# Order of the projections within a step of a self-attention pipeline

## The edit

In each step the bank's other users (y, x, keys, values, own tokens) come first, then the output projection, then the queries' projection. Before, it was queries, output projection, the others. VectorE takes the copies in the same order of the bank's uses, with `oT_rest` ahead of the queries' copy, where it had been behind it.

```diff
@@ book_all
             for u in range(N + STEPS):
                 blk, i = divmod(u, STEPS)
-                if next_q(u):
-                    uses.append(("q",) + next_q(u))
                 if i == Y_BACK and blk:
                     uses.append(("y", blk - 1))
...
                 if i == OWN_STEP and blk:
                     uses.append(("own", blk - 1))
+                if next_q(u):
+                    uses.append(("q",) + next_q(u))
@@ vector
-                    if next_q(u):
-                        q_copy(*next_q(u))
-                    if 0 <= u - V_LAG < N:
-                        oT_rest(u - V_LAG)
-                    if u < len(wo_raw):
-                        split_weights(WO0 + u)
-                    if blk and i == Y_COPY:
-                        yT_copy(blk - 1)
                     if blk and i == Y_BACK:
                         finish(PER * (blk - 1), 0)
...
                     if blk and i == OWN_STEP:
                         own_add(blk - 1)
+                    if 0 <= u - V_LAG < N:
+                        oT_rest(u - V_LAG)
+                    if next_q(u):
+                        q_copy(*next_q(u))
+                    if u < len(wo_raw):
+                        split_weights(WO0 + u)
+                    if blk and i == Y_COPY:
+                        yT_copy(blk - 1)
@@ tensor
                     if 0 <= u - V_LAG < N:
                         weigh(u - V_LAG)
-                    if next_q(u):
-                        project_q(*next_q(u))
-                    if 0 <= (u - 5) // 2 < PAIRS:
-                        project_o((u - 5) // 2, (0, 1) if u % 2 else (2, 3))
                     if blk and i == Y_BACK:
                         transpose_y(blk - 1)
...
                     if blk and i == OWN_STEP:
                         take_own(blk - 1)
+                    if 0 <= (u - 5) // 2 < PAIRS:
+                        project_o((u - 5) // 2, (0, 1) if u % 2 else (2, 3))
+                    if next_q(u):
+                        project_q(*next_q(u))
```

## The computation

```python
q = (x @ Wq.T + bq).reshape(B, S, H, HD).transpose(0, 2, 1, 3)
k = (x @ Wk.T + bk).reshape(B, S, HK, HD).transpose(0, 2, 1, 3)
v = (x @ Wv.T + bv).reshape(B, S, HK, HD).transpose(0, 2, 1, 3)
...
logits = jnp.concatenate([scores, sink], axis=-1)
probs = jax.nn.softmax(logits, axis=-1)[..., :-1]
o = jnp.einsum('bhqk,bhkd->bhqd', probs, v)
...
return o @ Wo.T + bo
```

## The kernel as it stood

| what | value |
|---|---|
| median of 3 runs | 1750.92 us (1748.11 to 1890.58) |
| the profiled execution | 1751.7 us, span of the slowest core 1749.9 us |
| stretch 100 to 1250 us (self-attention), 1150 us | PE busy 1095.92, DVE 900.68, ACT 900.28, POOL 579.14 us |
| granted clock there | 0.99 |
| L550, queries' copy a_qT, DVE | 684 ns each, x256 |
| L594, second half a_oT_l, DVE | 688 ns each, x256 |
| L498, first half a_oT_h, ACT | 609 ns each, x256 |

### Its profile

How to read it: one execution, slowest core, us unless ns; L and a number is a source line. 1 busy time by engine, 2 the same in 40 slices (tenths; PEclk the granted TensorE clock), 3 DMA queues, 4 the chain that set the end, 5 groups by cost and what they waited for, 6 DMA issues and landing times. The chain is left out here.

```text
span 1749.9 us, 57619 instructions; the slowest of 8 cores (1733.7 to 1749.9 us)
## 1 busy us (share of the span) xinstructions
PE 1534.2 (88%) x22196; PEld 1207.8 (69%) x22196; DVE 1160.7 (66%) x2600; ACT 1142.7 (65%) x5227; POOL 721.2 (41%) x1111
## 2 busy tenths in 40 slices
PE   4899999999999999999999999999188398898694
PEld 3677777777777787777777777777156265687372
DVE  3668787787877778787787877877344243334455
ACT  2787877878787787877877878788055043332362
POOL 1235454554545445454554545545422122241130
PEclk9999999999999999999999999999599677798897
DMA  6000000000000000000000000000301600000000
GB/s 169 4 7 6 10 7 9 10 6 9 7 9 9 7 9 6 10 9 7 9 6 10 9 6 10 6 7 5 84 1 51 207 1 1 0 1 1 1 2 6
DMA packets 42928, 32.01 MB, mean 18 GB/s; under 512 B 25824, under 2 KB 38176, under 8 KB 42144
## 3 DMA queue, kind: packets, MB, share of 16 engines
q1 hardware_dynamic: 42656, 28.32, 6.1%
HBM read 23.84 MB, written 0.26 MB: 14 GB/s over the span
## 5 line engine op out<-in xcount | busy, mean ns | idle before, releaser
L489 ACT ACTIVATE room<-a_s,a_shift 128x129 f32<-128x129 f32 (+1 forms) x2048 | 676.1, 357 | 63.2 <-DVE a_shift L579 27.9
L445 POOL TENSOR_TENSOR room<-room,a_rden 128x516 f32<-128x516 f32 (+1 forms) x512 | 416.0, 833 | 591.4 <-DVE a_rden L585 591.4
L489 ACT ACTIVATION_READ_ACCUMULATOR room<-a_s,a_shift 128x1 f32 x2048 | 453.5, 221 | 0.0
L578 DVE TENSOR_REDUCE a_shift<-a_s 128x4 f32<-128x516 f32 x256 | 178.0, 695 | 102.4 <-PE a_s L768 98.6
L503 ACT ACTIVATE room<-a_pt 128x384 f32<-128x384 f32 x256 | 125.7, 491 | 180.9 <-PE a_pt L783 180.7
L550 DVE TENSOR_TENSOR a_qT<-a_work,a_bq 128x512 f32<-128x512 f32 x256 | 175.1, 684 | 99.9 <-PE a_work L701 99.6
L768 PE MATMUL a_s<-a_kT,a_qT 64*64 64x128 f32 (+1 forms) x8192 | 224.0, 248 | 0.0
L768 PEld LDWEIGHTS a_s<-a_kT,a_qT 64*64 64x64 f32 x8192 | 195.5, 135 | 0.0
L594 DVE TENSOR_TENSOR a_oT_l<-a_po,a_oT_h 128x512 fp32r<-128x512 f32 x256 | 176.1, 688 | 11.3 <-ACT a_oT_h L498 11.3
L701 PE MATMUL a_work<-a_xT_h,a_wq_h 128*128 128x256 f32 x512 | 171.6, 335 | 4.6 <-DVE a_wq_l L536 2.0
L798 PE MATMUL a_po<-room,a_v 128*64 128x256 f32 x1024 | 167.5, 405 | 1.0 <-DVE a_oT_l L594 1.0
(11 more groups left out here) (409 smaller groups left out, 2940.4 us busy)
## 6 DMA issues: line engine op xcount, KB each, us to landing
a_early_v<-a_v SPq DMA_DIRECT2D x256, 16.0 KB, 1.8
a_x<-x SPq DMA_DIRECT2D x16, 128.0 KB, 2.5
w_f_w<-L_ffn_w1T SPq DMA_DIRECT2D x1, 2048.0 KB, 10.3
w_f_w<-L_ffn_w3T SPq DMA_DIRECT2D x1, 2048.0 KB, 16.1
w_g_keys<-L_attn_keys SPq DMA_DIRECT2D x1, 2048.0 KB, 10.1
nx_all<-L_attn_WqT SPq DMA_DIRECT2D x1, 1536.0 KB, 11.6
room<-L_xattn_a_li_w SPq DMA_DIRECT2D x5, 256.0 KB, 6.3
nx_all<-L_attn_WqT SPq DMA_DIRECT2D x1, 512.0 KB, 7.5
```

The costliest lines, as they stand in the source:

```text
L445: ins = pool.tensor_tensor(tiles, tiles, rden[:, u % 2, seg:seg + 4].rearrange("p (h a) -> p h a", a=1).broadcast_to([128, 4, width]), ALU ...
L489: ins = act.activation(probs[:, u % P_RING, to:to + width], s[:, pr * R_W + first:pr * R_W + first + width], ACT.Exp, bias=shift[:, par, s ...
L578: dve.tensor_reduce(late, tiles[:, :, :, 0:L_W], X_AXIS, ALU.max, negate=True).then_inc(shift_ready, 1)
```

## Measured

New time over old: 1.0066, so slower.

The changed kernel is slower by two thirds of a per cent: the ratio to the kernel before is 1.0066, 95% interval [1.0037, 1.0095]. It compares runs of 1761.07 and 1762.35 us with runs of 1748.11 to 1751.37 us before; two more runs of the changed kernel, 1793.26 and 1798.66 us, in which one die had a lower clock, and one of 1890.58 us before are left out of it (the median of all four runs is 1777.8 us).

What follows compares the result with a forecast made beforehand. Self-attention was taken as bound by TensorE, busy 95% of its window. Terms of -6 (bank waits removed), +19 (x step) and +7 us (serial loop) made +20 us, so 1771 us, with 1746 to 1795 us holding it 8 times in 10.

Steps and rivals of the forecast that it cites:

- The x step: In the x step, the queries' projection waits nearly 1.5 us for the bank instead of 0.2; 15 blocks cost 19 us.
- The serial loop on VectorE and ScalarE: Work from one shift to the next becomes serial, about 4.35 against 4.16 us a step; 7 us for the phase.
- The keys: At the keys' projection, the 4.7 us of waits for the bank go, part of about -6 us.
- The values: Most of the 18.5 us of bank waits stays, with the queries waiting for the values' copy behind the same normalization.
- The result's transposes (y) and own tokens: At these bank uses, a few tenths of a us per block go; with the keys' 4.7 us, about -6 us.

## Review

### Why the prediction held, and which of its terms were off

The prediction said 1771 us, +20 us, within 2% and on the slower side. Measured was a ratio of 1.0066, 11 to 12 us, a little over half of it. The main cause was right in mechanism and size; the four others were off, and their errors partly cancel, so that part of the closeness is luck. Point by point, for 15 blocks:

**The x step: +19 us predicted, 1.26 x 15 = 18.9 us measured. This is the main cause of the slower time.** The prediction said that the queries' projection would wait nearly 1.5 us there for the shared PSUM bank, as ScalarE takes xT (the transposed x) only after `oT_h` and VectorE takes its half after that. In the trace TensorE stood still for 1.43 us at this place. With x alone put back behind the queries, and the rest of the change kept, the kernel went from 0.66% slower to 0.38% faster than the kernel before, and with x alone moved ahead in the kernel before it was 1.04% slower, with the x step at 5.96 us instead of 4.74. With ScalarE's copy of xT ahead of `oT_h` the x step shrank from 6.00 to 5.50 us.

**The serial loop on VectorE and ScalarE: +7 us predicted, nothing measured. This step of the prediction failed.** The loop did form: VectorE's idle time ahead of the shifts, for the scores, fell from 97.2 to 31.4 us, and its idle time ahead of `oT_l`, for `oT_h`, rose from 6.7 to 139.9 us. But the prediction added full durations, 2.95 + 0.69 + 0.69, rounded up to 4.35 us a step. Two such instructions in a row start only 0.60 us apart, and the loop takes 4.18 us against TensorE's 4.16. In the plain steps VectorE falls behind by that little: counted from the start of TensorE's step, the shifts start at 1.24 us in step 11 and at 1.34 us in step 15 (medians), and in the step behind that longer one at 1.24 us again. TensorE waits for none of it; a plain step stayed at 4.16 to 4.17 us. The Trainium skill, page "VectorE: DVE Perf Modes", section "The DRAIN you can't avoid", says that the next instruction doesn't start until the pipe has emptied unless it is one that isn't held, which starts earlier. The trace shows the earlier start: instructions of 0.68 to 0.69 us start at 641.52, 642.12 and 642.72 us.

**The keys: -4.7 us predicted, none measured. This failed too.** The prediction took the keys' wait for removable. It was 0.17 us in each of 28 projections, and it moved to the queries' projection behind the keys, 4.7 us again: the keys' copy is as long as the queries' (0.69 us) and ends no earlier against the output projection that covers it. The key steps kept their 5.28 us.

**The values: expected to stay, +0.1 us a step measured, 3 us in all.** The reason given, the copy stands behind the same normalization work on VectorE, was right: with that work moved behind the values' copy, the wait fell from 22.0 to 4.6 us, and the kernel was 0.31% faster than the kernel before. The order of the projections only decides which of them pays.

**The result's transposes (y) and own tokens: about -1 us predicted, 0.27 + 0.39 us a block measured, -10 us.** This was the largest mis-sized term. As the last users of the bank they had waited 0.17 us each (what waited, for whom, total us, times, longest):

```profile
PE a_work L826 <- DVE a_qT L550: 2.5, 15, 0.2
PE a_work L839 <- DVE a_qT L550: 2.4, 14, 0.2
```

The idle time is only half of what such a wait costs. The own tokens before, and then the same step after the change:

```profile
630.45 0.28 PE L817 MATMUL a_py<-a_oT_h,a_wo_l 128*128 128x256 f32 x1
630.90 0.68 PE L839 MATMUL a_work<-a_x,w_own_positions 128*128 128x128 f32 x4 [0.17 <-DVE a_qT L550]
```

```profile
635.21 0.71 PE L839 MATMUL a_work<-a_x,w_own_positions 128*128 128x128 f32 x4
...
636.36 0.28 PE L817 MATMUL a_py<-a_oT_h,a_wo_l 128*128 128x256 f32 x1
636.48 0.28 PE L701 MATMUL a_work<-a_xT_h,a_wq_h 128*128 128x256 f32 x1
```

Matmuls that follow at once start 0.12 us apart and overlap; a user that waits for the bank starts 0.45 us after the last one. A wait of 0.17 us thus costs 0.33 us, and two of them, 0.66 us a block, are the measured gain; its split into 0.27 and 0.39 us differs from that by up to 0.07 us of gaps to the neighbouring matmuls. The copies of these two products are short (0.42 and 0.29 us) and end while the output projection runs or as it ends, so nearly nothing of the wait comes back. The same count fits the x step: 1.43 + 0.16 us of lost overlap, less the 0.33 us of before, is 1.26 us.

So the steps add up to +19 - 10 + 3 = +12 us. The predicted +20 us differs from that by the loop (+7), the keys (-5), the gain at the result's transposes and own tokens (+9) and the values (-3).

The Trainium skill, page "Perfetto Trace Analysis", section "Matmuls", advises that independent groups of matmuls rotate through different PSUM banks, so that the copying of one overlaps the next. The trace of the changed kernel agrees in what one shared bank leaves open: 46.8 us of TensorE's time in a stretch of 1150 us were waits for three copies. Whether a second bank would win them back wasn't tried; the kernel already holds eight in this phase (three for scores, two for the transposed probabilities, three of one each).

### What to carry to other kernels

When several products share one bank, look at the order of the engines that empty it, not only at the order in which they are made. In this kernel the product that leaves slowly (through ScalarE, which was busy, and then VectorE) did best with the longest way to the next use, and the short ones did best where the output projection follows them. For the values, moving the wait from one projection to another removed nothing while the copy stood behind the same work; moving that work did. And when a loop or a wait is to be costed, take the distances between the starts of neighbouring instructions: the durations made the loop too long (4.35 instead of 4.18 us), and the idle time made the handoff too cheap (0.17 instead of 0.33 us).

### What the runs showed of the hardware

The scaling step of the normalization, 128x128 on VectorE, took 0.87 us beside GpSimd's division and 0.34 us right behind it. GpSimd in the value step of the changed kernel, and in that with the normalization behind the values' copy:

```profile
687.44 1.62 POOL L445 TENSOR_TENSOR room<-room,a_rden 128x516 f32<-128x516 f32 x2 [1.78 <-DVE a_rden L585]
```

```profile
678.38 1.63 POOL L445 TENSOR_TENSOR room<-room,a_rden 128x516 f32<-128x516 f32 x2 [1.80 <-DVE a_rden L585]
```

The first division had just begun when the scaling step started at 687.71; the second had ended at 680.01, and the scaling step started at 680.04. In the first case the scaling step ended at 688.58. Of the two divisions in that row the one of 128x516 takes 1.05 us on average; if it was the first, it ended at about 688.49 (an estimate: 687.44 + 1.05), just ahead of that. Of 32 such instructions in self-attention, 30 took 0.86 to 0.87 us in the changed kernel; with the normalization behind the values' copy 16 still took 0.87 to 0.88 us, and the 14 that had moved took 0.34 to 0.35 us. So about a third of the 1.53 us that held up the values' copy was the difference between the two durations, and not work.

The Trainium skill, page "SBUF — State Buffer", section "SBUF: two separate sides", says that GpSimd and a VectorE instruction in a two-port mode, or one with two SBUF inputs against a GpSimd instruction that reads SBUF, share one pair of ports as an exclusive lock that is held for a whole instruction. The pair 0.87 and 0.34 us agrees with it, if the scaling step ran in such a mode, which no row shows; no run took GpSimd's division away to prove it.
